# Attention rows written among the value transfers, and x1 stored from ScalarE's DMA queue

### Which function is being tuned?

```python
def csa(x, w_qkv, w_v, w_proj):                 # layer 0: x = x + csa(gn(x), ...)
    att = einsum('bhwc,oc->bhwo', x, w_qkv)      # per pixel: 4 heads x 9 x 9
    att = softmax(att.reshape(B, N, 4, 9, 9).transpose(0, 2, 1, 3, 4) * scale)
    patches = stack([pad(x)[:, di:di+H, dj:dj+W] for di in range(3) for dj in range(3)], 3)
    v = einsum('pij,bnpj->bnpi', w_v, patches.reshape(B, N, 9, C))
    v = v.reshape(B, N, 9, 4, 32).transpose(0, 3, 1, 2, 4)
    out = einsum('bhnpq,bhnqd->bhnpd', att, v)   # nine outputs per pixel
    y = fold(out)                                # each added at its own offset (di, dj)
    return einsum('bhwc,oc->bhwo', y, w_proj)
x = x + csa(gn(x), w_qkv, w_v, w_proj)           # gn: group norm, 32 groups; the sum is x1
x = x + conv3x3(sign(bn(gn(x))), sign(W) * mean|W|)
```

### What does the change do?

The write of the attention rows, with its wait, moves from behind the ten value transfers to between the fourth and the fifth. The store of x1, with its wait, moves from SyncE to the end of ScalarE's step, so that it goes through ScalarE's DMA queue; the last waits on the stores move with it. Transfers, sizes and buffers are the same.

```diff
                             sp.wait_ge(vlo_done, 3 * s)
                             for t in range(TILES):
+                                if t == 4:
+                                    sp.wait_ge(alo_done, s)
+                                    sp.dma_start(a_d[half][1:W + 1], a_s[:, half].rearrange("p k r l d -> p (k r l d)")).then_inc(s_wa[half], 16)
                                 j0, j1 = int(t == 0), JT - int(t == TILES - 1)
...
                             if u % 2 == 0 and valid(i, u, -1):
                                 load_values(i, u)
-                                sp.wait_ge(alo_done, s)
-                                half = place(i, u, -1)[0] // 2
-                                sp.dma_start(a_d[half][1:W + 1], a_s[:, half].rearrange("p k r l d -> p (k r l d)")).then_inc(s_wa[half], 16)
                             if u % 2 == 1 and valid(i, u, -2):
                                 load_bands(i, u)
-                            if valid(i, u, -6):
-                                slot, it = place(i, u, -6)
-                                sp.wait_ge(x1_done, s - 5)
-                                sp.dma_start(x1_d[bass.ds(2 * s - 12, 2)].rearrange("r w c -> w r c"), x1_s[:, slot]).then_inc(s_st[slot], 16)
 
                         run_steps(sp, step)
-                        for k in range(4):
-                            sp.wait_ge(s_st[k], 16 * IT)
...
                                                ps_y[:].rearrange("p a (w r) -> p a r w", w=W)[:, :, 2:4, :], ACT.Copy).then_inc(carry_done, 1)
 
+                            if valid(i, u, -6):
+                                slot, it = place(i, u, -6)
+                                act.wait_ge(x1_done, s - 5)
+                                act.dma_start(x1_d[bass.ds(2 * s - 12, 2)].rearrange("r w c -> w r c"), x1_s[:, slot]).then_inc(s_st[slot], 16)
+
                         run_steps(act, step)
+                        for k in range(4):
+                            act.wait_ge(s_st[k], 16 * IT)
```

### What did one profiled run look like?

How to read it: one execution, slowest core, us unless ns; L and a number is a source line. 1 busy time by engine, 2 the same in 40 slices (tenths; PEclk the granted TensorE clock), 3 DMA queues, 4 the chain that set the end, 5 groups by cost and what they waited for, 6 DMA issues and landing times. The chain is left out here.

```text
span 3484.7 us, 158867 instructions
## 1 busy us (share of the span) xinstructions
PE 2853.2 (82%) x64859; PEld 2591.0 (74%) x64859; DVE 2372.5 (68%) x3770; ACT 1459.3 (42%) x2220; POOL 1914.4 (55%) x2452
## 2 busy tenths in 40 slices
PE   7778788878888888878887878888888888768887
PEld 3367778877777877777877878777778777657777
DVE  9866666666666666656665656666666666569998
ACT  4454444444444444444444444444444444311121
POOL 1055655555565655556655556665555665525555
PEclk9899998999999998999998999999899999879999
DMA  6467667776777777767767777777777777636665
GB/s 240 171 166 194 180 189 196 194 192 182 187 189 194 194 193 194 194 184 191 194 187 187 192 192 196 196 188 187 191 188 195 196 194 192 187 96 176 177 176 161
DMA packets 629673, 650.85 MB, mean 187 GB/s; under 512 B 46560, under 2 KB 461220, under 8 KB 625064
## 3 DMA queue, kind: packets, MB, share of 16 engines
q1 hardware_dynamic: 629160, 642.58, 67.9%
HBM read 188.34 MB, written 152.06 MB: 98 GB/s over the span
## 5 line engine op out<-in xcount | busy, mean ns | idle before, releaser
L675 PE MATMUL ps_y<-band,vt 117*64 117x45 f16 (+1 forms) x40960 | 914.7, 209 | 436.8 <-issue 253.5
L675 PEld LDWEIGHTS ps_y<-band,vt 117*64 117x64 f16 x40960 | 851.8, 122 | 511.7 <-issue 288.7
L734 ACT ACTIVATE v_s<-ps_v 128x768 f16<-128x768 f32 x768 | 621.4, 809 | 1231.0 <-PE ps_v L641 1228.8
L807 DVE TENSOR_TENSOR v_s<-ps_v,v_s 128x768 f16<-128x768 f32 x768 | 721.4, 954 | 509.5 <-ACT v_s L734 507.1
L641 PE MATMUL ps_v<-wv_h,xn 128*128 128x128 f16 x9216 | 973.6, 229 | 18.3 <-issue 10.2
L641 PE MATMUL ps_v<-wv_l,xn 128*128 128x128 f16 x4608 | 876.5, 229 | 3.6 <-issue 3.5
L887 POOL TENSOR_TENSOR an<-e,ri 128x648 f32<-128x648 f32 x256 | 481.1, 1879 | 715.3 <-issue 556.5
L641 PEld LDWEIGHTS ps_v<-wv_h,xn 128*128 128x128 f16 x9216 | 780.8, 103 | 51.0 <-issue 9.4
L862 POOL TENSOR_TENSOR a_s<-an,a_s 128x648 f16<-128x648 f32 x256 | 376.0, 1469 | 393.3 <-ACT a_s L762 391.1
L641 PEld LDWEIGHTS ps_v<-wv_l,xn 128*128 128x128 f16 x4608 | 473.6, 103 | 28.4 <-issue 7.3
L780 DVE TENSOR_REDUCE mx<-ps_l 128x36 f32<-128x324 f32 x512 | 252.0, 492 | 337.8 <-PE ps_l L651 337.4
(11 more groups left out here) (179 smaller groups left out, 3383.2 us busy)
## 6 DMA issues: line engine op xcount, KB each, us to landing
vt<-v_s SPq DMA_DIRECT2D x1024, 234.0 KB
band<-a_scratch SPq DMA_DIRECT2D x1664, 50.6 KB
a_scratch<-a_s SPq DMA_DIRECT2D x128, 648.0 KB, 5.5
vt<-v_s SPq DMA_DIRECT2D x256, 216.0 KB
xc<-in_x SPq DMA_DIRECT2D x32, 1024.0 KB, 4.8
x_in<-in_x SPq DMA_DIRECT2D x256, 128.0 KB, 4.1
x_scratch<-x_s SPq DMA_DIRECT2D x256, 128.0 KB, 4.5
x<-x_scratch SPq DMA_DIRECT2D x128, 256.0 KB, 2.9
```

Source lines behind the costliest of these rows:

```text
L675: last = pe.matmul(o[:, col:col + hi - lo, r:r + 3], vt[0:KT, slot // 2, t, row, 64 * h:64 * h + 64], win[:, h, l, lo:hi, :], start=tile = ...
L734: act.activation(vp[:, :, :, 0, :], ps_v[(u + g) % 2][:, 0:768].rearrange("p (q h d) -> p q h d", q=3, d=HD), ACT.Copy).then_inc(vhi_done, 1)
L807: dve.tensor_tensor(vp[:, :, :, 1, :], ps_v[(u + g) % 2][:, 0:768].rearrange("p (q h d) -> p q h d", q=3, d=HD), vp[:, :, :, 0, :], ALU.su ...
```

### How fast was the old version?

| | before |
|---|---|
| times, us | 3498.94, 3469.11, 3485.40 (median 3485.4) |
| profiled execution: own time / span, us | 3486.44 / 3484.7 |
| busy share PE, DVE, ACT, POOL | 82%, 68%, 42%, 55% |
| DMA moved, mean | 650.85 MB, 187 GB/s |
| write of the rows `a_scratch<-a_s`, issue to landing | 5.5 us (128 times) |
| store of x1 `x_scratch<-x_s`, issue to landing | 4.5 us (256 times) |

### Faster or slower?

New time over old: 0.918, so faster.

The changed kernel takes 3200.5 us (median of 3192.07 to 3202.32), the kernel before 3487.2 us beside it: ratio 0.918, 95% interval 0.913 to 0.922. That is 287 us less than before, and about 150 us more than the 3050 us forecast.

The account below looks back on a forecast made before the run. SyncE's stream of issues was taken to bound layer 0. Saving 3.9 us a turn over some 126 turns gave about 490 us, with about 55 given back: 3485 - 490 + 55 = 3050 us, range 2950 to 3190.

Parts of the forecast that it names:

- SyncE bounds the kernel: In layer 0, SyncE's stream of issues is busy nearly without a break, 21.6 us a turn of two steps.
- The wait for the write is worth 2.0 us a turn: SyncE's band loads wait for the write to land, 2.0 us each; issued six value transfers earlier, it should have landed.
- The two stores are worth 1.9 us a turn: On SyncE, one x1 store with its gaps costs about 1.2 us, the second about 0.7; both go away.
- The rows are ready, and ScalarE can carry the stores: GpSimd's operation on the rows started before the turn's value transfers; ScalarE, busy 273 of 600 us, can take the stores.
- The step that failed: On SyncE, value transfers at 1.0 us each and bands at 0.37 were taken as issue costs that stay.
- 55 us given back in all: Allowance of about 55 us off the gain, for TensorE nearly level with SyncE and DMA engines at a higher share.
- the forecast's 18 us for TensorE: TensorE is busy 499.6 of 600 us, 18.0 us of a turn of 21.6.
- the 17.7 us for SyncE: SyncE's new turn after the change would be about 17.7 us, nearly level with TensorE.
- the loss by competition: Write and stores slow value issue from 1.0 to 1.3 us, ScalarE's evictions held back: about 3560 us; slower chance 0.03.
- The mean DMA share of 0.72: DMA engines at a share of 0.72 before the change would come to 0.87 after it.

### Why the forecast had the direction and the cause, and the gain fell short of it by 150 us

The main cause of the measured outcome: in layer 0 SyncE's stream of DMA issues sets the pace, and writing the attention rows among the value transfers removes its wait for that write to land, 2.09 us a turn down to 0.14. The write moved alone took 3274.4 us against 3484.9, 210 of the 287 us.

**SyncE bounds the kernel: right.** Before the change its waits for computing engines were small (some 43 us in the stretch from 400 to 2700 us), and the 2 us wait for the write was the largest hole in its turn. Taking holes and issues away shortened the turn from 22.37 to 20.14 us.

**The wait for the write is worth 2.0 us a turn: right.** 1.95 us went. With six value transfers issued between the write and the bands, the write (5.9 us from issue to landing after the change) is in when the bands come up.

**The two stores are worth 1.9 us a turn: a little high, and they do not add by themselves.** Issue and gaps gave 1.45 us; most of the gaps beside the stores stayed without them. Another 0.38 us came from x loads that issue faster. With the stores moved and the write left late, the kernel took 3463.0 us, 22 less: the wait grew from 2.0 to 3.7 us and took most of it.

**The rows are ready, and ScalarE can carry the stores: right.** SyncE does not wait for the attention rows at the write's new place, and a store costs ScalarE 0.38 us of issue.

**The step that failed:** the value transfers at 1.0 us and the bands at 0.37 were taken as costs of issue that stay, with 55 us given back in all. They did not stay: values went from 9.75 to 10.69 us a turn, bands from 4.52 to 5.01, the write from 0.96 to 1.13, 1.61 us a turn, about 206 us over 128 turns. That is some 150 us more than the allowance, as much as is missing; what the stores fell short by and what the x loads gave nearly cancel. Part of what looked like issue was, by the run with half the bytes that is told below, waiting until the transfers ahead had moved on. In both kernels the first three values of a turn issue in 0.84 to 0.87 us each on average, and later ones in up to 1.34 before and 1.51 after: a steady sum hid a floor and a queue on top.

Two runs show that transfers outside SyncE's stream slow its issues, and a third that the bytes count. With the write issued from ScalarE's queue the kernel took 3224.0 us, and the value transfers slowed by 1.17 us a turn, about what SyncE had saved (1.13). With x1 stored twice from ScalarE's queue it took 3266.1 us, SyncE's own transfers slowing by 0.52 us a turn. With half the bytes in each value transfer, the other half of the values left at zero, and the same number of transfers and rows, it took 2925.0 us: the values issued in 8.79 us a turn, and the turn came to 18.06 us, TensorE being busy 97% of the time. That turn is near the forecast's 18 us for TensorE, but it does not bear out the 17.7 us for SyncE, whose issues came to 15.05 us a turn in that run.

**The range failed with it.** It ended at 3190 us; the loss by competition was known as a way to a slower kernel, but as an unlikely case, not as a part of the likeliest. The mean DMA share of 0.72 looked like room; the forecast had it rise to 0.87 (0.72 x 21.6 / 17.7 is 0.88), and it came to 0.74. Stretches of the kernel before, the first with values on the way and the two others with bands, suggest why it was not (busy time of PE, PEld, DVE, ACT, POOL, then clock, DMA share, GB/s):

```profile
1602.00:1610.00 8.00, 6.55 (x156) 6.27 (x158) 2.95 (x6) 2.13 (x4) 3.22 (x3) 0.57 0.77 221
1617.00:1621.00 4.00, 4.00 (x113) 3.72 (x111) 3.58 (x8) 2.40 (x5) 2.59 (x2) 1.00 0.55 91
1619.00:1622.50 3.50, 3.50 (x61) 3.21 (x55) 2.03 (x7) 1.93 (x3) 3.26 (x4) 1.00 0.70 87
```

A share of 0.77 of 16 engines is 12.3 engines, 0.55 is 8.8 and 0.70 is 11.2; the stretch with 0.55 begins some 0.5 us before the first bytes of the bands move. And after the change, with the write among the values:

```profile
1604.00:1611.00 7.00, 7.00 (x211) 6.57 (x210) 5.34 (x9) 4.53 (x8) 6.04 (x9) 1.00 0.86 275
```

The Trainium skill, "DMA: Bandwidth & Descriptors", under "Why a DMA increments its semaphore by 16 and not by 1", says that a transfer runs on the largest number of engines up to 16 that divides the slowest dimension of both its sides, and on the lowest-numbered ones. By the shapes here that is 13 engines for most value transfers (from 13 partitions with 9 rows each, to 117 partitions) and 9 for a band load (9 partitions), an estimate from that page. The trace agrees for the values (12.3) and does not settle it for the bands: 11.2 is more than nine, but packets overlap (at 1602.15 us 21 are on the way at once), so that a share is no exact count of engines. On this reading the engines of the value transfers would have been nearly full while the mean stood at 0.72. No run here spread the transfers over more engines, so which part of the way the bytes wait for (these engines, or the memories at either end) stays open.

The same page, under "Issuing engines are not separate DMA queues", says that transfers run on the same 16 engines whoever issues them, and that a second issuer only saves time of issue. The run with the write on ScalarE's queue agrees with the first part; of the second, the measurement decides: there SyncE saved no issue time, 18.23 us of issues a turn against 18.11. Moving the two stores once the write was early saved 0.31 us of issue a turn (18.42 to 18.11) of the 1.16 that they had taken.

### What carries over to other kernels?

When a DMA issuer bounds a kernel, split each transfer's issue time into its floor (the shortest single one) and the rest: the rest is backlog, and it grows when a wait that let the engines catch up is taken out. Read the DMA share stretch by stretch, not as a mean, since a share of 0.77, as here with values alone on the way, may be all that the transfers of that stretch can use. A transfer moved to another queue is only worth what it stood in the way of: here the stores were worth 22 us alone and 74 us once the wait was gone.

### What did the runs show of the hardware that was not expected?

- Moving a 648 KB write out of SyncE's queue did not free that queue: SyncE's issues took 18.23 us a turn without it and 18.11 with it.
- Halving the bytes of a value transfer at the same number of rows took the mean issue from 1.07 to 0.88 us, and the shortest stayed at about 0.82.
- In the changed kernel TensorE spent less time on the same work, with less idle time between: its busy time fell from 2853.2 to 2770.1 us with the same 64,859 matmuls, the mean granted clock rising from 0.925 to 0.967. That is part of why a TensorE turn of 18.7 us before (1838.79 busy of 2200 us, in turns of 22.4) was no lower bound: with half the bytes, its turn was 18.06.
